# Two scans and fewer operations for part 0's slot positions, and single transfers, three per block, on GpSimd

### What is the reference?

```python
h = _layernorm(x) * (1 + ca) + sa
x = x + ga * attention(h)                       # 16 heads, causal
h = _layernorm(x) * (1 + cb) + sb
logits = einsum('btd,ed->bte', h, gate_w) + expert_bias   # 12 experts
topk_logits, topk_idx = top_k(logits, 2)
topk_w = softmax(topk_logits)
w = einsum('btk,btke->bte', topk_w, one_hot(topk_idx, 12))
y_e = silu(h @ w1[e].T) @ w2[e].T               # 8 networks, 512 hidden
x = x + gb * (sum_e w[e] * y_e + sum(w[8:]) * h)
```

### Which lines change?

The chain lays its tables out by expert instead of by tile, so that one scan over 192 elements, restarted at each expert by a table of flags, replaces the doubling prefix sum, and one scan over 8 replaces the seven additions of the base. The first constant table becomes "tri - ones" once, ahead of the matmul. Slot positions go straight to integers. Ranks, positions and the tokens' extra columns are computed in one turn of the loop (lag 6 instead of 7 and 8), the zero experts' weights at lag 9. The table of experts by tile, for all parts, is computed at the end of `place`. GpSimd issues single transfers instead of pairs, three per block over the last four blocks instead of four over the last three; part 0 still has 10 of its 24 tiles scattered in `route`. The diff, cut:

```diff
-SCATTERING = 3
-EARLY = 2 * SCATTERING + 4
+SCATTERING = 4
+EARLY = 10
...
     def chosen(self, dve, s, r):
+        s.mark(dve.memset(self.flags[:, :, :], 1.0))
         s.link(dve.tensor_copy(self.idxf[:, :, :], r["topi"][:, self.at, 0:2]))
+        s.mark(dve.memset(self.flags[:, :, 0:1], 0.0))
...
-        s.link(dve.tensor_tensor(self.ohs[:, :, :], self.oh[:, 0, :, 0:E], self.oh[:, 1, :, 0:E], ALU.add))
+        s.link(dve.tensor_tensor(self.ohs[:, :, :].rearrange("p e n -> p n e"), self.oh[:, 0, :, 0:E], self.oh[:, 1, :, 0:E], ALU.add))
...
     def ranks(self, dve, s, r, bank):
+        s.link(dve.tensor_tensor_scan(cum[:, :, :].rearrange(flat), self.flags[:, :, :].rearrange(flat), bank[:, 256:256 + w], 0.0, ALU.mult, ALU.add))
+        s.mark(dve.tensor_scalar(self.cnt_i[:, :], cum[:, :, n - 1], float(P - 1), None, ALU.add))
         for c in range(2):
             s.mark(dve.tensor_reduce(r["zero"][:, c, self.at], self.oh[:, c, :, E:ET], AX_X, ALU.add))
-        s.mark(dve.tensor_copy(rank[:, :, :], bank[:, 0:w]))
-        s.link(dve.tensor_copy(cum[:, 0, :, :], bank[:, 256:256 + w]))
-        s.link(dve.tensor_tensor(rank[:, :, :], rank[:, :, :], cum[:, 0, :, :], ALU.subtract))
-        src, sh = 0, 1
-        while sh < n:
-            s.mark(dve.tensor_copy(cum[:, 1 - src, 0:sh, :], cum[:, src, 0:sh, :]))
-            s.link(dve.tensor_tensor(cum[:, 1 - src, sh:, :], cum[:, src, sh:, :], cum[:, src, 0:n - sh, :], ALU.add))
-            src, sh = 1 - src, 2 * sh
...
+        s.link(dve.tensor_tensor(rank[:, :, :].rearrange(flat), bank[:, 0:w], cum[:, :, :].rearrange(flat), ALU.add))
+        s.mark(dve.tensor_scalar(self.cnt_i[:, :], self.cnt_i[:, :], 7, None, ALU.arith_shift_right))
+        for c in range(2):
+            s.mark(dve.scalar_tensor_tensor(self.slot[:, c, :], r["spare"][:, self.at], float(c), r["zero"][:, c, self.at], ALU.add, ALU.mult))
+        s.wait()
         s.link(dve.tensor_copy(cnt[:, :], self.cnt_i[:, :]))
-        for e in range(1, E):
-            s.link(dve.tensor_tensor(base[:, e:e + 1], base[:, e - 1:e], cnt[:, e - 1:e], ALU.add))
...
+        s.link(dve.tensor_tensor_scan(tend, wide(r["ones"][:, 0:1], 1, E), cnt[:, :], 0.0, ALU.mult, ALU.add))
+        s.link(dve.tensor_tensor(base[:, :], tend, cnt[:, :], ALU.subtract))
+        s.link(dve.scalar_tensor_tensor(rank[:, :, :], wide(base[:, :, None], 2, n), float(P), rank[:, :, :], ALU.mult, ALU.add))
 
     def positions(self, dve, s, r, pos_done):
         for c in range(2):
...
+            s.mark(dve.tensor_tensor(self.sel[:, c, :, :], rank, self.oh[:, c, :, 0:E], ALU.mult))
+        s.wait()
+        s.link(dve.tensor_reduce(self.posf[:, :, :], self.sel[:, :, :, :], AX_X, ALU.add))
+        for c in range(2):
+            s.mark(dve.tensor_tensor(r["pos"][c][:, self.at], self.posf[:, c, :], self.slot[:, c, :], ALU.add))
+        s.wait()
+        dve.nop().then_inc(pos_done, 1)
...
+def tile_table(dve, s, r, p, cmp, eidf, last, turned):
+    tend, ht = r["tend"][:, p, :], SLOTS[p] + 2
+    s.mark(dve.tensor_scalar(last[:, :], tend[:, E - 1:E], 1.0, None, ALU.add))
+    s.link(dve.tensor_tensor(cmp[:, 0:ht, :], wide(tend[:, None, :], 1, ht), wide(r["iota_t"][:, 0:ht, None], 2, E), ALU.is_le))
+    s.mark(dve.tensor_copy(r["npair"][:, p, :], last[:, :]))
+    s.link(dve.tensor_reduce(eidf[:, 0:ht], cmp[:, 0:ht, :], AX_X, ALU.add))
+    s.mark(dve.tensor_scalar(r["npair"][:, p, :], r["npair"][:, p, :], 1, None, ALU.arith_shift_right))
+    s.link(dve.tensor_tensor(turned[:, 1:ht], eidf[:, 1:ht], eidf[:, 0:ht - 1], ALU.not_equal))
+    s.mark(dve.tensor_scalar(r["turn"][:, p, 1:ht], turned[:, 1:ht], 16.0, None, ALU.mult))
+    s.link(dve.tensor_scalar(r["eidf"][:, p, 0:ht], eidf[:, 0:ht], float(E - 1), None, ALU.min))
+    s.link(dve.tensor_copy(r["eid"][:, p, 0:ht], r["eidf"][:, p, 0:ht]))
...
-                blocks((0, output), (3, logits), (2, normed), (5, counts))
+                blocks((6, counts), (0, output), (3, logits), (2, normed))
...
+                def table(t):
+                    if t == 0:
+                        dve.wait_ge(c_ld, 16 * len(CONSTS))
+                        s.link(dve.tensor_tensor(r["tri"][:, :], r["tri"][:, :], r["ones"][:, :], ALU.subtract))
...
-                blocks((2, scales), (3, shifted), (5, top2), (0, attended), (1, residual), (5, chosen), (7, ranks), (8, extras), (8, positions))
+                blocks((2, scales), (3, shifted), (5, top2), (0, attended), (1, residual), (4, table), (5, chosen), (6, placed), (9, zeros))
...
-                todo = list(range(PARTS[0]))
+                todo = [(t, c) for t in range(PARTS[0]) for c in range(2)]
                 def scatters(t):
                     if t >= NB - SCATTERING:
                         pool.wait_ge(pos_done, 2)
                         pool.wait_ge(mult_done, t + 1)
-                        for _ in range(2):
-                            scatter_tile(pool, d, r, todo.pop(0), scat)
+                        for _ in range(3):
+                            scatter_row(pool, d, r, *todo.pop(0), scat)
                 blocks((0, modulate), (0, scatters))
-                while len(todo) > PARTS[0] - EARLY:
-                    scatter_tile(pool, d, r, todo.pop(0), scat)
+                while len(todo) > 2 * (PARTS[0] - EARLY):
+                    scatter_row(pool, d, r, *todo.pop(0), scat)
...
# place, VectorE, for each of the chains of parts 1 and 2:
                     chain.ranks(dve, s, r, ps[:, i, :])
+                    chain.positions(dve, s, r, pos_done)
                     dve.wait_ge(w_sig, i + 1)
                     chain.extras(dve, s, r)
-                    chain.positions(dve, s, r, pos_done)
+                    chain.zero_weights(dve, s, r)
+                for p in range(NPARTS):
+                    tile_table(dve, s, r, p, cmp, eidf, last, turned)
```

More of the change, by code:

```diff
@@ L178, in build @@
             r["pos"] = [c2.enter_context(nc.sbuf_tensor(f"pos{s}", [P, NT], I32)) for s in range(2)]
+            r["tend"] = c2.enter_context(nc.sbuf_tensor("tend", [P, NPARTS, E], F32))
             r["zero"] = c2.enter_context(nc.sbuf_tensor("zerof", [P, 2, NT], F32))
@@ L1243, in __init__ @@
         self.at = slice(self.t0, self.t0 + n)
[L1244 to L1249, removed]
+        self.dif, self.idxf = sb("dif", [P, n]), sb("idxf", [P, n, 2])
+        self.oh, self.ohs, self.flags = sb("oh", [P, 2, n, ET]), sb("ohs", [P, E, n]), sb("flags", [P, E, n])
+        self.cum, self.rank = sb("cum", [P, E, n]), sb("rank", [P, E, n])
+        self.cnt, self.cnt_i, self.base = sb("cnt", [P, E]), sb("cnt_i", [P, E], I32), sb("base", [P, E])
+        self.sel, self.posf, self.slot = sb("sel", [P, 2, n, E]), sb("posf", [P, 2, n]), sb("slot", [P, 2, n])
+        self.wtmp = sb("wtmp", [P, n])
     def chosen(self, dve, s, r):
+        s.mark(dve.memset(self.flags[:, :, :], 1.0))
         s.link(dve.tensor_copy(self.idxf[:, :, :], r["topi"][:, self.at, 0:2]))
+        s.mark(dve.memset(self.flags[:, :, 0:1], 0.0))
         for c in range(2):
@@ L1256, in chosen @@
                                      wide(r["iota_e"][:, None, :], 1, self.n), ALU.is_equal))
-        s.mark(dve.memset(self.base[:, :], 0.0))
         s.wait()
-        s.link(dve.tensor_tensor(self.ohs[:, :, :], self.oh[:, 0, :, 0:E], self.oh[:, 1, :, 0:E], ALU.add))
+        s.link(dve.tensor_tensor(self.ohs[:, :, :].rearrange("p e n -> p n e"), self.oh[:, 0, :, 0:E], self.oh[:, 1, :, 0:E], ALU.add))
     def difference(self, dve, r, done):
@@ L1281, in extras, with zero_weights @@
                 s.mark(dve.tensor_copy(r["h2"][:, lo:hi, C + 2 + NBP * c + j], r["w12"][:, lo:hi, c]))
+        s.wait()
+    def zero_weights(self, dve, s, r):
         s.mark(dve.tensor_tensor(r["wz"][:, self.at], r["zero"][:, 0, self.at], r["w12"][:, self.at, 0], ALU.mult))
@@ L1286, in counts @@
     def counts(self, pe, r, bank):
-        ohs, w = self.ohs[:, :, :].rearrange("p t e -> p (t e)"), self.n * E
+        ohs, w = self.ohs[:, :, :].rearrange("p e t -> p (e t)"), self.n * E
         pe.matmul(bank[:, 0:w], r["tri"][:, :], ohs, start=True, stop=True)
@@ L1294, in ranks @@
         p, n, w = self.p, self.n, self.n * E
-        cum, rank, cnt, base, tend = self.cum, self.rank, self.cnt, self.base, self.tend
+        cum, rank, cnt, base, tend = self.cum, self.rank, self.cnt, self.base, r["tend"][:, self.p, :]
+        flat = "p e t -> p (e t)"
+        s.link(dve.tensor_tensor_scan(cum[:, :, :].rearrange(flat), self.flags[:, :, :].rearrange(flat), bank[:, 256:256 + w], 0.0, ALU.mult, ALU.add))
+        s.mark(dve.tensor_scalar(self.cnt_i[:, :], cum[:, :, n - 1], float(P - 1), None, ALU.add))
@@ L1306, in ranks @@
[L1306 to L1309, removed]
-        s.link(dve.tensor_copy(cnt[:, :], self.cnt_i[:, :]))
-        for e in range(1, E):
-            s.link(dve.tensor_tensor(base[:, e:e + 1], base[:, e - 1:e], cnt[:, e - 1:e], ALU.add))
@@ L1313, in ranks @@
```

(41 more changed lines are left out.)

### What does the profiler show before the change?

How to read it: one execution, slowest core, us unless ns; L and a number is a source line. 1 busy time by engine, 2 the same in 40 slices (tenths; PEclk the granted TensorE clock), 3 DMA queues, 4 the chain that set the end, 5 groups by cost and what they waited for, 6 DMA issues and landing times. The chain is left out here.

```text
span 2690.2 us, 47830 instructions
## 1 busy us (share of the span) xinstructions
PE 2493.1 (93%) x16108; PEld 1294.5 (48%) x16109; DVE 1917.3 (71%) x3294; ACT 1665.3 (62%) x2989; POOL 765.0 (28%) x896
## 2 busy tenths in 40 slices
PE   6987889999999999999999999999978469999998
PEld 3554233333333333333333333333257468889897
DVE  5987778878788788788788788788448445555543
ACT  2656357677777777777777777777744244454554
POOL 2545201111111121121111111111123727657544
PEclk8998789999999999999999999999988679999999
DMA  5798643253343342432442432310176446556564
GB/s 175 206 247 221 123 82 88 65 119 86 79 88 91 82 88 83 94 84 81 92 88 81 94 75 65 76 41 18 37 201 187 140 139 131 105 102 128 93 100 77
DMA packets 225081, 286.06 MB, mean 106 GB/s; under 512 B 29526, under 2 KB 178550, under 8 KB 224502
## 3 DMA queue, kind: packets, MB, share of 16 engines
q1 hardware_dynamic: 185596, 235.80, 34.7%
q0 software_dynamic: 32160, 41.57, 9.0%
q10 hardware_dynamic: 7136, 6.32, 0.7%
HBM read 143.64 MB, written 139.08 MB: 105 GB/s over the span
## 5 line engine op out<-in xcount | busy, mean ns | idle before, releaser
L236 DVE TENSOR_REDUCE mxc<-ps 128x2 f32<-128x1024 f32 (+4 forms) x1168 | 1297.9, 1149 | 313.9 <-PE ps L224 165.2
L1173 ACT ACTIVATE probs<-ps 128x512 f32<-128x512 f32 (+1 forms) x2240 | 1177.7, 588 | 460.6 <-PE ps L1130 448.8
L1130 PE MATMUL ps<-qs,ks 99*128 99x512 bf16 (+3 forms) x2560 | 733.0, 352 | 11.2 <-DMA qs<-m_t 7.2
L224 PE MATMUL ps<-ks,qs 96*128 96x512 bf16 (+3 forms) x2560 | 672.9, 353 | 28.6 <-DVE mxc L236 18.8
L1146 PE MATMUL ps<-probs,vs 128*32 128x512 f32 (+3 forms) x5120 | 600.4, 541 | 1.2 <-POOL probs L1063 1.2
L1130 PEld LDWEIGHTS ps<-qs,ks 99*128 99x128 bf16 x2560 | 214.6, 97 | 542.4 <-ACT probs L1173 389.4
L1063 POOL TENSOR_SCALAR_AFFINE_SELECT probs<-probs 128x512 f32<-128x512 f32 x256 | 161.7, 635 | 870.7 <-ACT probs L1173 870.6
L224 PEld LDWEIGHTS ps<-ks,qs 96*128 96x128 bf16 x2560 | 238.2, 99 | 249.3 <-DVE mxc L236 51.1
L1808 PE MATMUL ps<-x_t,w_at 128*128 128x128 f32 x2000 | 248.9, 278 | 14.1 <-ACT x_t L1849 11.9
L1808 PEld LDWEIGHTS ps<-x_t,w_at 128*128 128x128 f32 x2000 | 244.8, 194 | 26.5 <-issue 21.1
L1932 POOL DMA_INDIRECT out<-ys,idx x122 | 195.2, 1600 | 201.4 <-DMA out<-ys,idx 88.0
(11 more groups left out here) (173 smaller groups left out, 1811.1 us busy)
## 6 DMA issues: line engine op xcount, KB each, us to landing
ks<-k_parts SPq DMA_DIRECT2D x96, 256.0 KB, 4.2
qs<-q_parts SPq DMA_DIRECT2D x96, 256.0 KB, 4.1
xs<-slot_x SPq DMA_DIRECT2D x128, 131.0 KB, 2.1
v_ones<-vout SPq DMA_DIRECT2D x64, 256.0 KB, 3.6
vs<-v_ones SPq DMA_DIRECT2D x64, 256.0 KB, 3.3
attn_t<-o_sb SPq DMA_DIRECT2D x64, 256.0 KB, 2.8
slot_x<-zero SPq DMA_DIRECT2D x48, 262.0 KB, 2.5
q_parts<-parts SPq DMA_DIRECT2D x96, 128.0 KB, 2.6
```

Source lines behind the costliest of these rows:

```text
L224: ins = pe.matmul(o[:, h, :], qs[0:SROWS, h0 + h, i * P:(i + 1) * P], ks[0:SROWS, h0 + h, 512 * c:512 * c + w], start=first, stop=not diag ...
L236: return dve.tensor_reduce(mxc[:, h0:h0 + nh, i, c], unit_view(ps, u, at), AX_X, ALU.max)
L1130: ins = pe.matmul(o[:, h, :], ks[r][0:SROWS + MROWS, h0 + h, j * P:(j + 1) * P], qs[r][0:SROWS + MROWS, h0 + h, J * QJ + lo:(J + 1) * QJ], ...
L1173: act.activation(probs[:, (NKT * r + m) % NPB, h0:h0 + nh, 0:QJ - lo], st_view(r, s), ACT.Exp, scale=DH ** -0.5).then_inc(exp_done, 1)
```

### How long did it take before?

| | |
|---|---|
| median of 3 runs | 2697.86 us (2693.57 to 2698.83) |
| the profiled execution's own time, and its span | 2692.19 us, 2690.2 us |
| busy over the span: TensorE / VectorE / ScalarE / GpSimd | 93% / 71% / 62% / 28% |
| `route`, first to last multiplication on GpSimd | 1988.83 to 2105.71 us |
| VectorE busy, 2055 to 2085 us (30 us) | 27.59 us |
| GpSimd busy, 2085 to 2124 us (39 us) | 28.18 us |
| part 0's transfers, first and last start | 2089.70 and 2159.42 us |
| first output of `experts` on GpSimd | 2199.62 us |

### What was predicted before the run?

VectorE was taken to pace routing up to block 12, and GpSimd from there to the last transfer. Savings of 7.8 + 2.7 = 10.5 us off 2697.86 us gave about 2687 us, range 2679 to 2695 us.

### What happened to the run time?

About level: a run takes 0.47% less time than it did.

The changed kernel took 2683.08 us (median of 6 runs, 2681.05 to 2684.30) against 2694.47 us before (median of 6 runs, the three shown ahead and three more): 11.4 us less by the medians. The ratio, estimated from all runs and not as the quotient of the two medians (0.9958), is 0.9953, with a 95% interval of 0.9941 to 0.9966. Timed once more beside the last experiments it gave 0.9947 (0.9934 to 0.9961). The profiled execution took 2681.05 us, with a span of 2679.2 us.

A forecast was written before the change was run, and what follows sets the result against it.

The forecast's parts named there:

- 7.8 us ahead of block 12: Routing loop: with VectorE's chain for part 0's slot positions shortened, GpSimd's multiplication for block 12 should start some 7.8 us earlier.
- 2.7 us from there to GpSimd's last transfer in routing: GpSimd from block 12 on: three transfers per block fill the first pair's wait for VectorE, saving about 2.7 us.
- the 0.5 us that the forecast took off: VectorE in routing: two memsets and the subtraction from the triangle add about 0.5 us.
- GpSimd's own work, 39.9 us: GpSimd from block 12 to its last transfer: 20 transfers at 0.96 + 0.30 us, four multiplications at 2.90 + 0.78 us.
- the change leaves about 5 us: VectorE's two turns with part 0's slot positions, 13.3 us before, keep about 5 us of work.
- priced at 0.36 us each: VectorE's shortened chain: five operations of 192 elements were taken at 0.36 us each.
- almost without a gap: Routing stage: VectorE sets the pace, one block starting on GpSimd every 6.1 us, so all 13.3 us is on the path.
- the feared way to a slower kernel: Placing stage: three tile tables finish after the weight copies, giving about 2704 us; slower by over 0.2% had chance 0.05.
- move up whole: After routing: ScalarE's weight copies, ending at 2183.72 us before, and the experts should start earlier by the full saving.

### Why was the prediction right, and where a step was off?

**Main cause.** The change took 11.4 us off (2694.47 to 2683.08 us), and most of it comes from VectorE's work for part 0's slot positions in the routing loop. It fell from 13.37 us in two turns of the loop to 5.66 us in one, in turns that VectorE paces, and on GpSimd block 12's multiplication followed block 9's in 26.73 us instead of 34.82 us. With the transfers put back to their old order, so that only VectorE's part was left, that stretch was 26.38 us and the time 0.9973 of before (0.9963 to 0.9983). With GpSimd's new order of transfers alone, it stayed at 34.83 us, the stretch behind it became 2.5 us shorter, and the time was 0.9992 of before (0.9983 to 1.0000).

**Forecast and result.** The forecast was 2687 us (2679 to 2695), a fall of 10.5 us from 2697.86 us, the median of the first three runs. Over six runs the kernel before took 2694.47 us, so 3.4 of the 3.9 us between forecast and result lie in the starting point. The fall was made of 7.8 us ahead of block 12 and 2.7 us from there to GpSimd's last transfer in routing. From block 9 to block 12 the first trace gained 8.09 us and a second trace of the same kernel 7.61 us; the 0.5 us that the forecast took off for two memsets and a subtraction fall before block 9, where both traces lost 0.4 us. So 7.8 us stand against 7.69 and 7.23 us, and 2.7 us against 2.61 and 2.67 us.

**The transfers.** The step was that from block 12 on GpSimd's own work, 39.9 us, would be all that is left of 42.6 us. It was 40.03 us, and 40.13 us with this part alone. Before, GpSimd stood idle for 3.79 us between the multiplications of blocks 12 and 13; now three transfers stand there. That the sum came out so exactly was partly luck: the four multiplications took 10.0 us and not 11.6, as three of them took some 2.36 us instead of 2.90, the twenty transfers 21.8 us and not 19.2, as those right behind a multiplication took 1.22 to 1.72 us instead of 0.96, and the gaps 8.3 us and not 9.1.

**The chain's size.** The step "the change leaves about 5 us" was short: 5.66 us. Of the 7.7 us that left these turns, 2.8 us were the old tile table and 0.5 us the zero experts' weights, which are computed elsewhere now; the other 4.4 us come from the scans and from fewer operations. The two products of ranks and one-hot table, priced at 0.36 us each, took 1.14 us together, and the scan 0.55 us. The Trainium skill, "DVE: opcode table, instruction layouts, handler registers and perf-mode slots", section 6, says that the built-in scan over two tensors runs at half throughput. The trace agrees in direction: 0.55 us for 192 elements, where an addition of 192 took 0.35 us.

**The waits, the step that was missing.** The prediction took VectorE to work almost without a gap, so that each microsecond removed is one of time. It had gaps, and they moved. Before, in the turn ahead of the chain, VectorE stood idle for 3.24 us behind ScalarE's two function-table loads (1.28 us each). The change put the chain into that turn, so this wait is covered; in its place came waits of 2.67 us (3.07 us in the second trace) for TensorE and ScalarE. In the first trace 7.71 us less chain, 0.57 us less waiting and 0.19 us more of the rest make the 8.09 us. Old and new waits nearly cancel, and only for that reason was 7.8 us close: that was luck. That they need not cancel is shown by moving the new chain one turn later: the same operations then took 29.54 us from block 9 to 12, with waits of 3.52 and 2.08 us. Nor is the earlier turn good by itself: the old, long chain put whole into that turn took 36.49 us, more than the 34.82 us of before.

**Where the new waits come from.** With the new chain moved one turn later, TensorE waited 5.57 us for VectorE; in the turn behind, its granted clock was 0.50, that is 1.2 of 2.4 GHz, and 16 small matmuls took 3.56 us instead of 1.93. ScalarE's copy of the transposed block came late, the standard deviations behind it too, and VectorE waited 2.08 us. The old kernel paid the same slow turn (3.56 us, behind a wait of 6.71 us), but its second piece of chain stood there and covered it. The Trainium skill, "TensorE: Matmul & The Clock Gate", Part 1, says: "the default state is throttled, and activity releases the throttle." The trace with the chain one turn later agrees, with 0.97 from 2036 to 2045 us, when TensorE was busy for 7.57 of 9 us, and 0.50 behind the 5.57 us of waiting; the changed kernel's first trace fits less plainly, as its clock was 0.58 from 2041.0 to 2046.1 us, where TensorE was busy throughout. In that trace the clock thus fell before the chain, and VectorE waited 1.70 us for the two pairs of counting matmuls, of 0.85 us each. TensorE had stood idle for 1.43 us just before, but so it had with VectorE's part alone, where the same turn ran at a clock of 1.00, a pair took 0.49 us, no wait stood before the chain, and 2.08 us stood behind it. So the size of the new waits, 2.67, 3.07 and 2.44 us in three traces with the same work on VectorE, is not fixed by the code; what decides where the clock falls stays open.

**The table moved out of routing.** With part 0's tile table back in routing the stretch from block 9 to 12 took 30.41 us, against 26.38 to 27.21 us in the three traces of the new chain without it. The table itself is 2.34 us of that; the waits were 3.91 us against 2.44 to 3.07 us, and whether the table lengthened them is not shown. So moving it was a real part of the gain in routing. In the placing stage it cost nothing that can be seen: the feared way to a slower kernel, tables that end behind ScalarE's weight copies and a time of about 2704 us (a figure for which no sum was given), did not come, as VectorE ended there at 2158.45 us and ScalarE at 2171.32 us.

**What the traces do not settle.** The step that the later stages "move up whole" holds only roughly. Placing, from VectorE's first operation there to the last weight copy, took 59.21 us before and 58.36 to 61.99 us in the seven other traces; the experts, from there to the end, took 506.48 us and 504.34 to 509.39 us, whatever the kernel. The first three turns, from GpSimd's first multiplication to its fourth, took 17.67 us before and 15.49 us in the first trace after, but 17.75 us in the second, so 2.2 us of that profile's gain were chance. The stretches that the change touches give 10.3 us in the first trace (8.09 + 2.61, less 0.40 us more between blocks 3 and 9) and 9.9 us in the second. The first timing, 0.9953 (0.9941 to 0.9966), covers that; the second, 0.9947 (0.9934 to 0.9961), is about 14 us (10.5 to 17.8), and where the surplus lies was not found. Nor do the two parts timed alone, 0.9992 and 0.9973, reach it: together they give 0.9965, with wide intervals.

### What carries over to other kernels?

Where one engine paces a software-pipelined loop, write its time as work plus waits, turn by turn: work taken out is worth its length only if no wait grows in its place, and the same work can be cheaper one turn earlier, where the engine would wait for a table load anyway. A side job that stops the pacing engine's normal turn for several microseconds also starves TensorE: where TensorE had waited 5.57, 6.71 and 10.49 us here, the turn behind ran at the lower clock, and that comes back to the pacing engine as a wait unless it has other work there. For an engine that has its own work and a row of transfers behind it, put transfers where it would wait for another engine: that was worth 2.5 us here.

### What was not expected of the hardware?

- With the chain one turn later, a wait of 5.57 us was followed by a whole turn of TensorE at a granted clock of 0.50: 16 matmuls of 12 columns took 3.56 us instead of 1.93 us. In the changed kernel's first trace the clock was 0.58 in a stretch of 5.1 us in which TensorE was busy throughout.
- A product of two tables of 192 elements took 0.36 us with the ranks stored by tile and 0.57 us (1.14 us for two) with them stored by expert and read across; the sum of the two one-hot tables, written across, took 0.63 us instead of 0.36 us.
- The placing stage, the experts and the start of the loop differ by 2 to 5 us between traces of kernels that do the same there, so a change of 2.5 us had to be read from its own stretch and could not be read from the span.
